# The last pair of a selective scan: which engine multiplies by C in steps 24 to 29, and when TensorE adds the products

## The chip, the cores and the metric

The kernel runs on one core of a Trainium2 chip. A core has TensorE (matmul), VectorE, ScalarE, GpSimd and SyncE, each with a program and a queue of its own; they meet at semaphores. In the profile's rows they are PE (and PEld for its weight loads), DVE, ACT, POOL and SP. The metric is the device time of one execution in microseconds; the time given is the median of several runs. All arithmetic is in 32-bit floats.

## The reference, cut to what matters

The reference is a chain of four residual blocks on a tensor of 4 x 256 tokens x 256 features: attention, a mixture of experts, a pair of Mamba blocks (one forward, one over the reversed sequence), and a feed-forward layer whose weights come from a table of 16 values. The change touches the selective scan inside the Mamba blocks:

```python
def step(h, inp):
    dt_t, B_t, C_t, x_t = inp
    dA = jnp.exp(dt_t[..., None] * A)
    h = dA * h + (dt_t * x_t)[..., None] * B_t[:, None, :]
    y = jnp.einsum('bds,bs->bd', h, C_t)
    return (h, y)
...
return jnp.swapaxes(ys, 0, 1) + xi * D
```

There are 512 channels `d` and 16 states `s` per direction. For each channel and state, `h` is a linear recurrence along time; the output is the sum over the 16 states of `h` times the row `C` of that state, plus `xi * D`. Behind the scan the sum is multiplied by `silu(z)` and goes through an output projection.

## The kernel before, in words

The scan is cut into four segments: two directions by two halves of the tokens (512 columns each). A segment has 64 steps, in two pairs of 32. A step `n` is one block of 128 channels and one state; its tile is 128 x 512. A pair alternates between two channel blocks: step `n` of a pair belongs to block `n % 2` and state `n // 2`. The last pair of all (`LASTPAIR`, number 7) belongs to the backward direction. Steps are called by their number within the pair, 0 to 31.

What a step needs, engine by engine:

- ScalarE writes `exp(dt * A)` into one of four PSUM banks (`da`, and `side` as the fourth), with a column of zeros where a sequence begins (L2252, L2253). It may write a bank again once its last reader is through: the product on VectorE, or the scan alone if the product is on GpSimd (`read`). In the second case the zero column stays and isn't written again.
- GpSimd makes `uB`, the product of `u = dt * x` with the row `B`, for two steps at a time (L2155), in a ring of three (`UPAIRS`).
- VectorE runs the recurrence as one TENSOR_TENSOR_SCAN. If the product of the step is VectorE's, the scan works in place in PSUM (L2370); if it is GpSimd's, it writes `hS` in SBUF, a ring of four (`HBUF`, L2367), since GpSimd can't read that bank, and waits until the product four GpSimd steps back is done.
- The product with `C` comes next. VectorE's is written to `hV` (L2270, ring `CBUF` of four) and is issued behind the scan of the following step. GpSimd's is written to `hP` (L2165, ring `PBUF` of three). GpSimd's loop over `r` makes `uB` for steps 2r and 2r+1 and behind it the products, if any are its own, of steps 2r-4 and 2r-3 (`LATE` is 4).
- TensorE adds each product into one of two banks `ya`, one per channel block. In the last pair an add is a 128 x 512 matmul with the identity as its weights (L2391; in the profile two rows per add, merged as x2); in the other pairs it is four 128 x 128 ones (L2395). `summed(pair)` writes out the order of the adds; TensorE waits in that order.
- SP brings the broadcast rows `B` and `C` (`rows_B`, `rows_C`) in rings of three and five; a slot of `rows_C` is loaded again once the products of the steps that read it are done on both engines.

`on_pool(n)` decides whose product it is: GpSimd's for steps 1, 3, 5, 8, 10, 12, 15, 17, 19, 22, 24 and 26 of each pair, VectorE's for the others. `pool_steps` and `vector_steps` count such steps up to `n`, and every engine's waits are built from these counts.

At the end of the last pair VectorE's program is: scan 31, products 30 and 31, three slices of `lut_l` (table work for the next layer, L2049), the gates of the two blocks (`sz = ya * sz`, L2282), five more slices of `lut_l`, and two additions of the output projection into `acc` (L2054). Gate 0 waits for VectorE's adds up to step 30 and for all of GpSimd's; gate 1 for all. TensorE's last eight matmul rows (L1642, output projection) start behind gate 0, and the additions into `acc` wait for them. Then a block ends for all engines, and the closing block (`finish`) begins with transposes of `acc` (L2570), matmuls with `w_out` (L2576) and statistics.

Three constants carry the pace: PSTEP is 32, STEPS is 256, and LATE is 4.

Of the kernel before, what the change touches and what calls it, by code (L numbers as in the profile page):

```python
# [1287 lines left out]
PSTEP = 2 * DS  # L1288
SSTEP = 2 * PSTEP
STEPS = NSEG * SSTEP  # L1290
# [3 lines left out]
LATE = 4  # L1294
# [32 lines left out]

def on_pool(n):

    return n % PSTEP % 7 in (1, 3, 5) and n % PSTEP < PSTEP - LATE  # L1330


def pool_steps(n):

    full, part = divmod(n, PSTEP)
    return full * sum(on_pool(i) for i in range(PSTEP)) + sum(on_pool(i) for i in range(part))


def vector_steps(n):
    return n - pool_steps(n)  # L1340
# [35 lines left out]
def summed(pair):  # L1376

    order = []
    for n in range(pair * PSTEP, (pair + 1) * PSTEP):
        if not on_pool(n):  # L1380
            order.append(n)
        if n - LATE >= pair * PSTEP and on_pool(n - LATE):
            order.append(n - LATE)
    return order

# [29 lines left out]
def mamba(c, g, dram, wt, ws, acc, hh, hl, xn, sc, first_weights):  # L1415
# [28 lines left out]
    with ExitStack() as ctx:  # L1444
# [305 lines left out]
        def copy_sum(e, pair, b):  # L1750

            last = (pair + 1) * PSTEP
            e.wait_ge(s_av, vector_steps(last - 1 + b))
            e.wait_ge(s_ap, pool_steps(last))
            if pair:
                e.wait_ge(s_yb, 2 * pair - 1 + b)
            e.activation(sc.yT[:, b, :], ya[b][:, :], ACT.Copy).then_inc(s_yt, 1)
# [345 lines left out]
        with nc.Block() as block:  # L2103
            @block.sync
            def _(e):

                for j in range(TOPK - 2, -1, -1):
                    load_rows(e, g, dram, 1, j)
                first_weights()
                mamba_weights(c, dram, "bm", ws[1])  # L2110
                rows = STEPS // 2
                row = lambda r, at: dram["bc"][at + r % DS:at + r % DS + 1, half_of(r // (SSTEP // 2))].broadcast_to([P, HALF])
                for i in range(rows + BEHIND):
                    if i < rows:
                        if i % (SSTEP // 2) == 0:
                            e.wait_ge(s_bc, 16 * (i // (SSTEP // 2) + 1))
                        if i >= BROWS:
                            e.wait_ge(s_ub, i - BROWS + 1)
                        e.dma_start(RB[:, i % BROWS, :], row(i, 0)).then_inc(s_rb[i % BROWS], 16)
                    r = i - BEHIND  # L2120
                    if r >= 0:
                        if r >= CROWS:
                            e.wait_ge(s_hv, vector_steps(2 * (r - CROWS) + 2))
                            e.wait_ge(s_hp, pool_steps(2 * (r - CROWS) + 2))
                        e.dma_start(RC[:, r % CROWS, :], row(r, DS)).then_inc(s_rc[r % CROWS], 16)
# [262 lines left out]
            def _(e):  # L2388
# [65 lines left out]
                for pair in range(STEPS // PSTEP):  # L2454
                    seg = pair // 2
                    if pair % 2 == 0:
                        side = Side(side_tensor(e, seg))

                    side.advance(pair % 2 * PSTEP + AHEAD)
                    if pair:  # L2460
                        for b in range(2):
                            sum_back(e, pair - 1, b)
                    begun = 0
                    for i, n in enumerate(summed(pair)):
                        if n % 2 == begun and begun < 2:

                            skip(e, pair, begun)
                            begun += 1
                        if on_pool(n):
                            k = pool_steps(n)  # L2470
                            e.wait_ge(s_hp, k + 1)
                            add(n, hP[:, k % PBUF, :], s_ap)
                        else:
                            k = vector_steps(n)
                            e.wait_ge(s_hv, k + 1)
                            add(n, hV[:, k % CBUF, :], s_av)
                        side.advance(pair % 2 * PSTEP + i + AHEAD)
                    if pair % 2:
                        side.finish()
# [450 lines left out]
```

## Time and profile before

| | |
|---|---|
| median of three runs | 910.43 us (909.53 to 913.22) |
| profiled execution: its own time | 914.38 us |
| profiled execution: span from first to last instruction | 912.7 us |
| mean granted TensorE clock | 0.942 of full speed |
| busy: TensorE, VectorE, ScalarE, GpSimd | 82%, 84%, 59%, 72% of the span |
| VectorE scans in place, L2370 | 145 on `da`, mean 1219 ns |
| VectorE products, L2270 | 145 on `da`, mean 666 ns |
| GpSimd `uB`, L2155 | 127, mean 2356 ns |
| GpSimd products, L2165 | 96, mean 1269 ns |

The profile is one execution, taken by the hardware profiler. A row of the timeline gives the start, the time of the instructions merged in it (xN is their count), the engine, the line, the operation and the tiles; in brackets stands the idle time just before, if there was any, and what ended it. On VectorE and GpSimd the rows overlap slightly: an instruction starts before the row of the one before has ended, so what an instruction costs its engine is the distance from start to start. The granted clock (PEclk) is 1.00 at 2.4 GHz and 0.50 at 1.2 GHz.

### The profile page before, as it was taken

The page shows a single profiled execution, that of the slowest core. Times are in us where ns is not written, and L with a number is a line of the kernel's source. Part 1 is how long each engine was busy: PE and PEld are TensorE (multiplying, and loading weights), DVE is VectorE, ACT ScalarE, POOL GpSimd, SP SyncE. Part 2 cuts the span into 40 slices and gives each one's busy share as a digit, 9 for nine tenths or more (in the row PEclk, how much of TensorE's full clock was granted, in tenths as well). Part 3 has the DMA queues.
Part 4 walks back from the last instruction along what each step waited for, and adds up shares of the span by engine and source line. Part 5 has one row for each costly group of instructions (what it writes and reads, how often), then busy time and mean ns, then how long its engine had stood idle before and what let it go on. Part 6 is the DMA issues. An engine that isn't in the chain of part 4 may idle for free. (4 is left out here: it accounts for less than half of the span.)

```text
span 912.7 us, 13487 instructions
## 1 busy us (share of the span) xinstructions
PE 752.2 (82%) x3802; PEld 490.7 (54%) x3802; DVE 769.1 (84%) x1265; ACT 540.2 (59%) x1299; POOL 654.5 (72%) x454
## 2 busy tenths in 40 slices
PE   4889978799999995887857688785979766877998
PEld 2566655366666663435544455454645444432786
DVE  3688866778889896879979999999999999999843
ACT  1588854544444442677688877677785775652332
POOL 3178853477778773239989999999999999994000
PEclk9899997899999997898989799999999988799999
DMA  4000009499879945316556555656556565552001
GB/s 118 1 1 1 0 1 339 175 413 367 299 271 350 332 149 187 97 51 175 155 144 200 168 139 156 199 148 172 142 167 189 160 167 162 160 157 53 1 1 47
DMA packets 67348, 141.77 MB, mean 155 GB/s; under 512 B 12689, under 2 KB 23313, under 8 KB 65105
## 3 DMA queue, kind: packets, MB, share of 16 engines
q1 hardware_dynamic: 56960, 118.14, 41.9%
q0 software_dynamic: 6048, 18.59, 5.7%
q10 hardware_dynamic: 4272, 4.26, 1.4%
q8 instruction: 28, 0.46, 0.2%
q14 instruction: 40, 0.32, 0.1%
HBM read 129.92 MB, written 11.04 MB: 154 GB/s over the span
## 5 line engine op out<-in xcount | busy, mean ns | idle before, releaser
L2155 POOL TENSOR_TENSOR uB<-u,rows_B 128x1024 f32<-128x1024 f32 x127 | 298.2, 2356 | 0.8 <-DVE side L2370 0.4
L2370 DVE TENSOR_TENSOR_SCAN da<-da,uB 128x512 f32<-128x512 f32 x145 | 174.9, 1219 | 11.9 <-ACT da L2253 10.1
L2395 PE MATMUL ya<-ident,hV 128*128 128x128 f32 x560 | 95.1, 299 | 52.3 <-DVE hV L2270 52.3
L2165 POOL TENSOR_TENSOR hP<-hS,rows_C 128x512 f32<-128x512 f32 x96 | 121.8, 1269 | 8.5 <-PE ya L2395 3.5
L2395 PEld LDWEIGHTS ya<-ident,hV 128*128 128x128 f32 x560 | 70.8, 152 | 103.0 <-DVE hV L2270 76.5
L2367 DVE TENSOR_TENSOR_SCAN hS<-da,uB 128x512 f32<-128x512 f32 x86 | 103.6, 1204 | 6.9 <-issue 3.4
L1250 PE MATMUL gups<-wring,xT 128*128 128x448 f32 x252 | 104.9, 539 | 0.0
L2270 DVE TENSOR_TENSOR hV<-da,rows_C 128x512 f32<-128x512 f32 x145 | 96.6, 666 | 0.6 <-DMA rows_C<-bc_rows 0.6
L1158 POOL DMA_INDIRECT xg<-x_rows,li x63 | 70.3, 1115 | 37.1 <-issue 16.4
L1165 POOL DMA_INDIRECT y_rows<-y,yi x63 | 71.0, 1127 | 22.4 <-issue 17.4
L2252 ACT ACTIVATE da<-zero 128x2 f32<-128x2 f32 x145 | 25.0, 172 | 102.7 <-DVE hV L2270 101.9
L1086 DVE SCALAR_TENSOR_TENSOR lutw<-eq,lutb,lutw 128x865 f32<-128x865 bf16 x75 | 83.4, 1112 | 0.0
L2253 ACT ACTIVATE da<-dt,fm_A 128x510 f32<-128x510 f32 x123 | 81.7, 674 | 0.0
L372 POOL TENSOR_TENSOR prob<-prob,ri 128x1024 f32<-128x1024 f32 x32 | 60.6, 1895 | 22.9 <-DVE ri L535 22.9
L2253 ACT ACTIVATE da<-dt,bm_A 128x510 f32<-128x510 f32 x108 | 71.6, 674 | 0.0
L606 ACT ACTIVATE prob<-sps,mx 128x256 f32<-128x256 f32 x128 | 59.0, 479 | 7.3 <-DVE mx L531 7.2
L1250 PEld LDWEIGHTS gups<-wring,xT 128*128 128x128 f32 x252 | 47.4, 189 | 26.8 <-issue 23.5
L2395 PEld LDWEIGHTS ya<-ident,hP 128*128 128x128 f32 x336 | 42.6, 146 | 22.4 <-issue 19.9
L2395 PE MATMUL ya<-ident,hP 128*128 128x128 f32 x336 | 52.7, 281 | 0.0
L897 ACT ACTIVATE y<-yps 128x256 f32<-128x256 f32 x63 | 24.2, 384 | 47.3 <-DMA y_rows<-y,yi 32.7
L531 DVE TENSOR_REDUCE mx<-sps 128x4 f32<-128x1024 f32 x32 | 39.1, 1221 | 13.6 <-PE sps L436 12.6
L1505 PE MATMUL side<-raw,conv_diag 128*128 128x512 f32 x72 | 37.2, 598 | 4.6 <-ACT side L1721 4.6
(434 smaller groups left out, 1733.3 us busy)
## 6 DMA issues: line engine op xcount, KB each, us to landing
rows_B<-bc_rows SPq DMA_DIRECT2D x128, 256.0 KB, 3.6
rows_C<-bc_rows SPq DMA_DIRECT2D x128, 256.0 KB, 4.4
wring<-in_moe_own SPq DMA_DIRECT2D x31, 704.0 KB, 6.3
wring<-in_moe_two SPq DMA_DIRECT2D x16, 1024.0 KB, 16.2
rows_sum<-y_rows SPq DMA_DIRECT2D x7, 512.0 KB, 6.0
lut_i<-in_lut_idx SPq DMA_DIRECT2D x1, 2160.0 KB, 8.5
x<-in_x SPq DMA_DIRECT2D x4, 256.0 KB, 3.7
x_rows<-xnw ACTq DMA_DIRECT2D x1, 1024.0 KB, 14.6
```

The lines of the kernel that those rows point to most:

```text
L372: e.tensor_tensor(prob[:, u % NP, :, :], prob[:, u % NP, :, :], ri[:, u, :].unsqueeze(2).broadcast_to([P, GROUPS, SEQ]), ALU.mult).then_in ...
L1086: e.scalar_tensor_tensor(part, eq[:, n % 4, 0:LCH], g.lutb[:, l:l + 1], part, ALU.mult, ALU.add).then_inc(s_ad, 1)
L1158: e.indirect_dma_start(xg[:, t % XG, :], None, dram["xs"], bass.IndirectOffsetOnAxis(ap=li[:, t:t + 1], axis=0)).then_inc(s_xg[t % XG], 16)
L1165: e.indirect_dma_start(dram["ys"], bass.IndirectOffsetOnAxis(ap=ri[:, t:t + 1], axis=0), y[:, t % YB, :], None).then_inc(s_sc[t % YB], 16)
L1250: mm = e.matmul(gups[:, t % 2, 0:BOTH], xT[:, t % 2, k * P:(k + 1) * P], both[k], start=k == 0, stop=k == KC - 1)
L2155: e.tensor_tensor(uB[:, r % UPAIRS, :, :], u[:, d:d + 2, :], RB[:, r % BROWS, :].unsqueeze(1).broadcast_to([P, 2, HALF]), ALU.mult).then_i ...
L2165: e.tensor_tensor(hP[:, k % PBUF, :], hS[:, k % HBUF, :], RC[:, row % CROWS, :], ALU.mult).then_inc(s_hp, 1)
L2253: e.activation(to[:, :, rest], by_seq(dt[:, d, :])[:, :, rest], ACT.Exp, scale=ws[seg // 2].A[:, d, r % DS:r % DS + 1]).then_inc(s_da, 2 i ...
L2270: e.tensor_tensor(hV[:, k % CBUF, :], states[BANK[n]][:, :], RC[:, r % CROWS, :], ALU.mult).then_inc(s_hv, 1)
L2367: e.tensor_tensor_scan(hS[:, k % HBUF, way], a[:, way], uB[:, r % UPAIRS, b, way], 0.0, ALU.mult, ALU.add).then_inc(s_sc, 1)
L2370: e.tensor_tensor_scan(a[:, way], a[:, way], uB[:, r % UPAIRS, b, way], 0.0, ALU.mult, ALU.add).then_inc(s_sc, 1)
L2395: mm = e.matmul(ya[n % 2][:, part], at[:, part], g.ident[:, :], start=False, stop=False, is_transpose=True, skip_group_check=True)
```

## The change

In the last pair, the products of steps 24 to 29 are all GpSimd's; VectorE keeps those of steps 30 and 31. So steps 25, 27, 28 and 29 change engine, and their scans write `hS`. `summed` now lets a product of GpSimd be added up to four places behind the last step of the pair, so that the order at the end of the last pair is 30, 26, 31, 27, 28, 29, where it was 30, 26, 31. The other seven pairs keep their assignment and their order. `pool_steps` now counts step by step, since the pairs are no longer alike.

```diff
 def on_pool(n):
 
-    return n % PSTEP % 7 in (1, 3, 5) and n % PSTEP < PSTEP - LATE
+    pair, m = divmod(n, PSTEP)
+    if pair == STEPS // PSTEP - 1 and m >= PSTEP - 2 * LATE:
+        return m < PSTEP - 2
+    return m % 7 in (1, 3, 5) and m < PSTEP - LATE
 
 
 def pool_steps(n):
 
-    full, part = divmod(n, PSTEP)
-    return full * sum(on_pool(i) for i in range(PSTEP)) + sum(on_pool(i) for i in range(part))
+    return sum(on_pool(i) for i in range(n))
...
 def summed(pair):
 
     order = []
-    for n in range(pair * PSTEP, (pair + 1) * PSTEP):
-        if not on_pool(n):
+    first = pair * PSTEP
+    for n in range(first, first + PSTEP + LATE):
+        if n < first + PSTEP and not on_pool(n):
             order.append(n)
-        if n - LATE >= pair * PSTEP and on_pool(n - LATE):
+        if first <= n - LATE < first + PSTEP and on_pool(n - LATE):
             order.append(n - LATE)
     return order
```

## Rows read from the trace of the kernel before

**Rows 1.** The chain that ended last, in order of time: start, us, what.

```profile
843.08 0.04 issue
843.13 1.94 PE fo_t L2570 x16
845.07 3.47 PE fo_z L2576 x16
...
848.63 0.49 DVE x L2621
```

**Rows 2.** Timeline of VectorE, tail of the scan: start, us, instruction.

```profile
825.81 0.67 DVE L2270 TENSOR_TENSOR hV<-da,rows_C 128x512 f32<-128x512 f32 x1
826.39 1.22 DVE L2370 TENSOR_TENSOR_SCAN side<-side,uB 128x512 f32<-128x512 f32 x1
827.71 1.23 DVE L2370 TENSOR_TENSOR_SCAN da<-da,uB 128x512 f32<-128x512 f32 x1
...
831.24 1.23 DVE L2370 TENSOR_TENSOR_SCAN da<-da,uB 128x512 f32<-128x512 f32 x1
...
832.97 1.22 DVE L2370 TENSOR_TENSOR_SCAN side<-side,uB 128x512 f32<-128x512 f32 x1
834.10 0.67 DVE L2270 TENSOR_TENSOR hV<-da,rows_C 128x512 f32<-128x512 f32 x1
...
835.28 1.97 DVE L2049 TENSOR_TENSOR lut_l<-lutw,lut_h 128x540 fp32r<-128x540 f32 x3
837.18 1.28 DVE L2282 TENSOR_TENSOR sz<-ya,sz 128x512 f32<-128x512 f32 x2
838.38 3.23 DVE L2049 TENSOR_TENSOR lut_l<-lutw,lut_h 128x540 fp32r<-128x540 f32 x5
841.53 1.28 DVE L2054 TENSOR_TENSOR acc<-side,acc 128x512 f32<-128x512 f32 x2
```

**Rows 3.** Timeline of GpSimd, its last `uB` tiles and the product between them.

```profile
825.27 2.34 POOL L2155 TENSOR_TENSOR uB<-u,rows_B 128x1024 f32<-128x1024 f32 x1
827.58 1.26 POOL L2165 TENSOR_TENSOR hP<-hS,rows_C 128x512 f32<-128x512 f32 x1
828.80 2.34 POOL L2155 TENSOR_TENSOR uB<-u,rows_B 128x1024 f32<-128x1024 f32 x1
```

**Rows 4.** Timeline of TensorE, tail of the scan.

```profile
832.26 1.02 PE L2391 MATMUL ya<-hP,ident 128*128 128x512 f32 x2
...
834.83 1.12 PE L2391 MATMUL ya<-hV,ident 128*128 128x512 f32 x2 [0.59 <-DVE hV L2270]
835.79 1.02 PE L2391 MATMUL ya<-hP,ident 128*128 128x512 f32 x2
836.65 1.02 PE L2391 MATMUL ya<-hV,ident 128*128 128x512 f32 x2
837.91 3.70 PE L1642 MATMUL side<-sz,w_o 128*128 128x512 f32 x8 [0.24 <-DVE sz L2282]
```

**Rows 5.** Timeline of TensorE: rows elsewhere in the scan that follow idle time.

```profile
418.96 0.80 PE L1482 MATMUL side<-hh,wh_in 128*128 128x512 f32 x1 [3.50 <-ACT raw L1705]
...
471.19 1.97 PE L1764 MATMUL ya<-ident,y_turned 128*128 128x128 f32 x8 [5.43 <-ACT y_turned L1757]
...
775.35 0.82 PE L2395 MATMUL ya<-ident,hV 128*128 128x128 f32 x4 [2.33 <-DVE hV L2270]
```

**Rows 6.** Stretches of time: busy time of each engine, then PEclk, DMA share, GB/s.

```profile
418.00:419.00 1.00, 0.04 (x1) 0.04 (x1) 1.00 (x2) 0.97 (x3) 1.00 (x2) 0.50 0.43 127
424.00:425.00 1.00, 1.00 (x8) 0.82 (x7) 0.39 (x2) 0.96 (x2) 1.00 (x2) 0.93 0.69 139
...
475.00:476.00 1.00, 1.00 (x10) 1.00 (x9) 1.00 (x2) 0.21 (x1) 1.00 (x1) 0.83 0.00 0
785.00:786.00 1.00, 1.00 (x6) 1.00 (x5) 1.00 (x3) 0.64 (x3) 1.00 (x2) 0.53 0.85 301
822.00:836.00 14.00, 9.36 (x20) 3.31 (x20) 13.90 (x17) 3.57 (x8) 10.37 (x6) 1.00 0.33 79
```

**Rows 7.** Timeline of TensorE: a 128x512 pair and the next instruction, near 784 us.

```profile
783.12 1.91 PE L1620 MATMUL side<-sz,w_o 128*128 128x512 f32 x2
784.83 1.06 PE L2395 MATMUL ya<-ident,hV 128*128 128x128 f32 x4
```

## Prediction

> **What bounds the kernel now.** I read the chain that ended last first. It reaches back only to 843.1 us, where the closing block starts, because a barrier stands there; so the chain does not say what ends the scan, and that has to be read from the engines' timelines just ahead of it. The closing block itself is untouched. What can move is the moment at which it begins, and that is set by VectorE's last two additions into `acc` (841.53 plus 1.28 us) [rows 1, 2].
>
> Next I read VectorE's timeline over the tail of the scan. Steps are counted here within the last pair, 0 to 31. The scan of step 28 is the row at 827.71, of step 30 the row at 831.24, of step 31 the row at 832.97; the product of step 30, issued behind the scan of step 31, is the row at 834.10; then come three table slices, the two gates at 837.18, five table slices, and the additions [rows 2]. One sees an engine without a hole, so VectorE looks like the bound, and taking work from it looks like a gain.
>
> GpSimd's timeline shows the other half. Its `uB` for steps 28 and 29 ends at 825.27 + 2.34 = 827.61 and scan 28 starts at 827.71; its `uB` for steps 30 and 31 ends at 828.80 + 2.34 = 831.14 and scan 30 starts at 831.24 [rows 2, 3]. Both scans start 0.10 us behind GpSimd. The two engines are level here: whatever is put in front of the last `uB` delays scan 30 at once.
>
> Last I read TensorE's timeline. It adds products into `ya` in the order written out by `summed`: the product of step 24 was ready at 827.58 + 1.26 = 828.84, yet its add is the row at 832.26, behind VectorE's 27 and 28 [rows 3, 4]. At the end the order is 30, 26, 31. An add is one pair of rows: 0.96 us for one that follows a wait (834.83 to 835.79), 0.86 us for one that follows another add (835.79 to 836.65), and the last one's rows end 1.02 us after its start [rows 4]. So three adds stand behind the product of step 30.
>
> **The change, part by part.** *Taken from VectorE:* the products of steps 25, 27, 28 and 29, each worth 0.58 us of its time (825.81 to 826.39) [rows 2], 4 x 0.58 = 2.3 us. *Given to GpSimd:* the same four at 1.22 us each (827.58 to 828.80) [rows 3]. GpSimd's program puts products of steps 2r-4 and 2r-3 behind `uB` of 2r, so the product of 25 lands between the product of 24 and the last `uB`, and 26 to 29 all come behind that `uB`.
>
> *Scan 28 and 29.* The new products of GpSimd read from `hS`, a ring of four. Scan 28 now writes `hS` and must wait for product 24, which ends at 828.84, so it starts near 828.94 instead of 827.71; scan 29 waits for product 25 in the same way (828.80 + 1.26 = 830.06, start about 830.16). By themselves these two would let scan 30 run at about 831.3, that is, where it is now. I cost them at nothing, because the next wait covers them.
>
> *Scan 30.* The last `uB` starts at 828.80 + 1.22 = 830.02 and ends at 832.36; scan 30 starts at 832.46, 1.22 us later than before. Scan 31 follows 1.13 us behind (the pitch from 832.97 to 834.10) at 833.59, and the product of step 30 at 834.72 [rows 2, 3]. That is 0.62 us later than 834.10: of VectorE's 2.3 us nothing is left, since they turn into waits for GpSimd.
>
> *The adds.* By the new `summed` the end of TensorE's order is 22, 24, 25, then 30, 26, 31, 27, 28, 29. Six adds stand behind the product of step 30 instead of three, and 26 and 27, ready on GpSimd at about 833.6 and 834.8, cannot go ahead of 30. Add 30 starts 0.73 us behind its product's start (834.10 to 834.83) [rows 2, 4], at 835.45; then 0.96 + 4 x 0.86 = 4.40 us to the start of the sixth, 839.85, and 1.02 us more to its end, 840.87. GpSimd isn't late for this: product 28 ends near 836.05, and product 29, held by the ring of three `hP` until add 26 is done at about 837.4, ends near 838.8, a microsecond before its add.
>
> *The gates.* Both engines' sums must be complete for gate 0 (it waits for all of GpSimd's adds). From the end of a matmul to the VectorE instruction that waits for it take 0.10 us (845.07 + 3.47 = 848.54, then 848.63) [rows 1]. Gate 0 starts at 840.97 instead of 837.18: **+3.8 us at the full clock**. The three table slices in front of it are finished by about 837.9, so they no longer hide the adds. Behind the gates nothing changes: the eight output matmuls start 0.73 us after gate 0 (837.18 to 837.91) and hide the five remaining table slices (838.38 plus 3.23 us) as now, and the additions follow [rows 2, 4]. The whole shift arrives at the closing block.
>
> *The clock.* Between add 25, over at about 831.1, and add 30 at 835.45, TensorE has 4.4 us with nothing to do, after a thin stretch in which it adds only 22, 24 and 25. In the kernel before, the tail never has such a hole and the granted clock of 822 to 836 is 1.00, that is 2.4 GHz [rows 6]. Elsewhere in the scan, holes of 3.50 us (before 418.96) and 5.43 us (before 471.19) leave TensorE at 0.50, that is 1.2 GHz [rows 5, 6]. The stretch at the lower level ends at 424.14 (clock 0.93 in the row from 424 to 425, so 0.14 us of it low) and at 475.34 (0.83, so 0.34 us low): 5.2 and 4.2 us after work began again [rows 5, 6]. At the lower level a 128x512 pair takes 1.71 us (783.12 to the next at 784.83) where an add takes 0.86 [rows 4, 7], so half of such a stretch is lost: 2.6 or 2.1 us. Bounds are 0 (no fall) and 6 x 0.86 = 5.2 us (all six adds low). A hole of 4.4 us lies between the two measured ones, so I take their middle, **+2.3 us**.
>
> The Trainium skill (TensorE: Matmul & The Clock Gate, section HAM oscillation) warns that idle gaps between bursts of matmuls drop the array to its lower clock, so that the next burst starts cold; it speaks against this change. By it the sum is +6.1 us, by a clock that holds it is +3.8 us. The trace agrees with it at the two holes named.
>
> *The rest at nothing.* ScalarE skips two zero fills (the banks of steps 29 and 31 keep their zero column), off the path. SP's last reload of `rows_C` waits for products of steps 20 and 21, which stay where they were. The earlier pairs keep their order. The number of adds and matmuls is the same.
>
> **Sum.** The profiled execution takes 914.38 us (span 912.7 and 1.7 around it): 914.38 + 3.8 + 2.3 = 920.5. The median of the runs is 910.43, 0.4% lower; carried over as a difference, 910.43 + 6.1 = **916.5 us**, +0.67%. What a measurement of this kernel can tell from no change is about 0.5%, 4.55 us.
>
> **The rivals.** *The clock holds.* Only the order of adds costs: 910.43 + 3.8 = 914.2 (+0.42%). For it speaks that three adds still run between 825.5 and 831.1; against it, that both holes of comparable length have a low clock behind them [rows 5, 6]. Chance 0.18.
>
> *The clock stays low longer.* After the hole of 2.33 us before 775.35 the clock is low until 785.94 (0.53 in the row from 785 to 786), 10.6 us, because the work that follows comes with waits [rows 5, 6]. If it stays low for all six adds, 3.8 + 5.2 = 9.0 us, 919.4. Against it: here the six adds come without a wait between them. Chance 0.10.
>
> *Not slower: VectorE's time is what counts.* If GpSimd had stood 1.2 us or more ahead of scan 30, and TensorE took 26 and 27 while it waits, VectorE's 2.3 us would shorten the end: 910.43 - 2.3 = 908.1 (-0.26%). The point that decides is the margin of the last `uB` before scan 30; it is 0.10 us by the rows [rows 2, 3], and TensorE's add of 24 shows that a ready product waits its turn [rows 3, 4]. Chance 0.06.
>
> *The forecast* has 0.66, with a range of its own from 3.8 + 1.7 to 3.8 + 2.9, 915.9 to 917.1.
>
> **How the numbers follow.** Slower by over 0.5%: the forecast and the longer low clock, 0.66 + 0.10 = 0.76. Within 0.5%: the clock that holds and most of the last rival, 0.18 + 0.04 = 0.22. Faster: 0.02. The range runs from just under the clock that holds, 913.4, to just over the longest low clock, 919.8, so that it holds the cases on both sides of the forecast and part of the scatter of the runs.
>
> **What the profile after would show.** VectorE: waits of over a microsecond ahead of the scans of steps 28 and 30, scan 30 about 1.2 us later relative to the `uB` of steps 28 and 29, and some 5 us of idle ahead of the gates, released by TensorE's `ya`. GpSimd: four products in a row at the end, 1.22 us apart but for the last. TensorE: a hole of over 4 us, then six adds back to back, the first of them 1.7 us apart and a granted clock of 0.50 that returns to 1.00 before the last. I am wrong if the six adds run 0.86 us apart (then the clock held), if the last `uB` does not delay scan 30, or if the gates do not wait for TensorE at all.

## The result and the profile after

The changed kernel takes 917.87 us (median of 27 runs) where the kernel before takes 912.39 us (27 runs). The ratio of the means is 1.0069, with a 95% interval from 1.0051 to 1.0087: 6.3 us slower, between 4.7 and 7.9 (the medians differ by 5.5). 916.5 us and +0.67% were forecast. The forecast shift of 6.1 us lies in the interval; the forecast time is 1.4 us low. It was built on a median of three runs, 910.43 us, and that of the 27 runs is 2.0 us higher.

The two profiled executions differ by less, 912.7 and 916.4 us of span, because the part ahead of the change, the same program in both, happened to take 2.70 us less in the second. So the tail has to be read from a common point. I take the start of scan 24, the last scan ahead of the first product that changes engine. In the kernel before it is this row of VectorE's timeline:

```profile
821.85 1.22 DVE L2367 TENSOR_TENSOR_SCAN hS<-da,uB 128x512 f32<-128x512 f32 x1 [0.59 <-ACT da L2253]
```

With the change it starts at 819.15. VectorE's timeline after, to be held against [rows 2] (lines of the code are three higher):

```profile
819.15 1.22 DVE L2370 TENSOR_TENSOR_SCAN hS<-da,uB 128x512 f32<-128x512 f32 x1 [0.59 <-ACT da L2256]
...
826.26 2.45 DVE L2370 TENSOR_TENSOR_SCAN hS<-da,uB 128x512 f32<-128x512 f32 x2 [1.94 <-POOL hP L2168]
829.75 1.23 DVE L2373 TENSOR_TENSOR_SCAN da<-da,uB 128x512 f32<-128x512 f32 x1 [1.05 <-POOL uB L2158]
...
832.01 0.67 DVE L2273 TENSOR_TENSOR hV<-da,rows_C 128x512 f32<-128x512 f32 x1
...
833.19 1.97 DVE L2052 TENSOR_TENSOR lut_l<-lutw,lut_h 128x540 fp32r<-128x540 f32 x3
840.89 1.29 DVE L2285 TENSOR_TENSOR sz<-ya,sz 128x512 f32<-128x512 f32 x2 [5.73 <-issue]
```

One sees three waits where there were none: scan 28 waits for GpSimd's `hP`, scan 30 for its last `uB`, and the gates for 5.73 us. The row calls this last wait "issue", which names no releaser; gate 0 starts 0.09 us behind the end of TensorE's last add (840.80, below), as a gate that waits for the adds would. From scan 24 to gate 0 it was 837.18 - 821.85 = 15.33 us; it is 840.89 - 819.15 = 21.74 us, 6.41 more. From gate 0 to the end of the span it is 75.5 us in both. So everything that was lost was lost in this stretch.

GpSimd, against [rows 3]:

```profile
824.87 2.48 POOL L2168 TENSOR_TENSOR hP<-hS,rows_C 128x512 f32<-128x512 f32 x2
827.32 2.33 POOL L2158 TENSOR_TENSOR uB<-u,rows_B 128x1024 f32<-128x1024 f32 x1
829.62 3.70 POOL L2168 TENSOR_TENSOR hP<-hS,rows_C 128x512 f32<-128x512 f32 x3
836.69 1.26 POOL L2168 TENSOR_TENSOR hP<-hS,rows_C 128x512 f32<-128x512 f32 x1 [3.37 <-PE ya L2394]
```

Two products stand in front of the last `uB`, three behind it, and the fourth, of step 29, waits 3.37 us for an add to free its buffer in the ring of three; it ends at 837.95.

TensorE, against [rows 4]:

```profile
826.18 2.88 PE L2394 MATMUL ya<-hP,ident 128*128 128x512 f32 x4 [2.33 <-POOL hP L2168]
832.74 2.08 PE L2394 MATMUL ya<-hV,ident 128*128 128x512 f32 x2 [3.68 <-DVE hV L2273]
834.60 1.92 PE L2394 MATMUL ya<-hP,ident 128*128 128x512 f32 x2
836.31 1.91 PE L2394 MATMUL ya<-hV,ident 128*128 128x512 f32 x2
838.02 2.78 PE L2394 MATMUL ya<-hP,ident 128*128 128x512 f32 x6
841.64 3.70 PE L1645 MATMUL side<-sz,w_o 128*128 128x512 f32 x8 [0.84 <-DVE sz L2285]
```

The granted clock in three stretches of it (third number from the right):

```profile
827.00:828.00 1.00, 0.90 (x2) 0.30 (x2) 1.00 (x2) 0.00 (x0) 1.00 (x2) 0.93 0.00 0
828.00:829.00 1.00, 1.00 (x2) 0.00 (x0) 0.70 (x1) 0.00 (x0) 1.00 (x1) 0.50 0.02 8
838.00:839.00 1.00, 1.00 (x4) 0.50 (x3) 0.00 (x0) 0.00 (x0) 0.00 (x0) 0.95 0.00 0
```

The adds of 30, 26 and 31 start 1.86, 1.71 and 1.71 us apart, at 1.2 GHz; the last three (x6) take 2.78 us together, at 2.4 GHz. The clock fell at about 827.9 and rose at about 838.1, 5.4 us after add 30 began. From add 30 to the end of the sixth add it is 840.80 - 832.74 = 8.06 us, where 5.42 was worked out for the full clock: 2.64 us are the clock's.

### The profile page after: what moved, and what is told of

Its sections match the earlier page's. It is cut to its first block and busy times, and to the rows that moved or that the text cites. A ratio compares the mean times of both kernels' runs of the same rounds, so it can differ in the third digit from the quotient of the medians.

```text
span 916.4 us, 13487 instructions
## 1 busy us (share of the span) xinstructions
PE 760.6 (83%) x3802; PEld 495.9 (54%) x3802; DVE 766.9 (84%) x1261; ACT 538.7 (59%) x1297; POOL 661.5 (72%) x458
## 5 line engine op out<-in xcount | busy, mean ns | idle before, releaser
L2373 DVE TENSOR_TENSOR_SCAN da<-da,uB 128x512 f32<-128x512 f32 x142 | 171.1, 1218 | 12.0 <-ACT da L2256 9.4
L2398 PE MATMUL ya<-ident,hV 128*128 128x128 f32 x560 | 97.7, 306 | 48.4 <-DVE hV L2273 48.3
L2168 POOL TENSOR_TENSOR hP<-hS,rows_C 128x512 f32<-128x512 f32 x100 | 127.1, 1272 | 10.3 <-PE ya L2394 3.4
L2398 PEld LDWEIGHTS ya<-ident,hV 128*128 128x128 f32 x560 | 72.8, 156 | 99.9 <-DVE hV L2273 73.0
L2370 DVE TENSOR_TENSOR_SCAN hS<-da,uB 128x512 f32<-128x512 f32 x89 | 107.0, 1203 | 7.7 <-issue 2.1
L2273 DVE TENSOR_TENSOR hV<-da,rows_C 128x512 f32<-128x512 f32 x142 | 94.5, 665 | 0.7 <-DMA rows_C<-bc_rows 0.6
L1158 POOL DMA_INDIRECT xg<-x_rows,li x63 | 67.8, 1077 | 37.0 <-issue 13.7
L1165 POOL DMA_INDIRECT y_rows<-y,yi x63 | 75.1, 1192 | 21.2 <-issue 17.4
L2398 PE MATMUL ya<-ident,hP 128*128 128x128 f32 x336 | 54.8, 289 | 0.0
```

Source lines behind the costliest of these rows:

```text
L1158: e.indirect_dma_start(xg[:, t % XG, :], None, dram["xs"], bass.IndirectOffsetOnAxis(ap=li[:, t:t + 1], axis=0)).then_inc(s_xg[t % XG], 16)
L1165: e.indirect_dma_start(dram["ys"], bass.IndirectOffsetOnAxis(ap=ri[:, t:t + 1], axis=0), y[:, t % YB, :], None).then_inc(s_sc[t % YB], 16)
L2168: e.tensor_tensor(hP[:, k % PBUF, :], hS[:, k % HBUF, :], RC[:, row % CROWS, :], ALU.mult).then_inc(s_hp, 1)
L2273: e.tensor_tensor(hV[:, k % CBUF, :], states[BANK[n]][:, :], RC[:, r % CROWS, :], ALU.mult).then_inc(s_hv, 1)
L2370: e.tensor_tensor_scan(hS[:, k % HBUF, way], a[:, way], uB[:, r % UPAIRS, b, way], 0.0, ALU.mult, ALU.add).then_inc(s_sc, 1)
L2373: e.tensor_tensor_scan(a[:, way], a[:, way], uB[:, r % UPAIRS, b, way], 0.0, ALU.mult, ALU.add).then_inc(s_sc, 1)
```

## The experiments

The theory (A): the adds that stand behind the product of step 30, and the low clock that TensorE's hole brings them, set the gates. The rival (B): GpSimd is late, by its `uB` and its four products, and sets them whatever TensorE does. All runs are read from the start of scan 24 to the start of gate 0; the two columns of times below are in us, from one profiled execution each. The ratio is that of the whole kernel.

| run | scan 24 to product 30 | to gate 0 | ratio to before (95%) |
|---|---|---|---|
| before | 12.25 | 15.33 | 1 |
| the change | 12.86 | 21.74 | 1.0069 (1.0051 to 1.0087) |
| change, order of adds by readiness | 12.86 | 19.13 | 1.0055 (1.0033 to 1.0077) |
| change, holes filled | 12.87 | 19.11 | 1.0037 (1.0014 to 1.0060) |
| change, both | 12.87 | 17.67 | 1.0018 (0.9993 to 1.0042) |
| change, 25 back to VectorE | 11.65 | 19.51 | 1.0054 (1.0025 to 1.0083) |
| before, add of 27 held | 12.25 | 21.44 | 1.0068 (1.0043 to 1.0092) |
| before, held and filled | 12.27 | 18.51 | 1.0041 (1.0019 to 1.0063) |
| only 28 and 29 to GpSimd | 11.65 | 14.74 | 0.9978 (0.9953 to 1.0002) |

What the tail of each profile gains or loses against 15.33 us lies within the interval of that run's ratio (6.41 us are 0.70%, 2.34 us are 0.26%). But the intervals of neighbouring runs overlap: the times bear the tails out, and the finer differences between the runs rest on the traces.

**Order of the adds.** The edit, in `summed`:

```diff
             order.append(n - LATE)
+    if pair == LASTPAIR:
+        order[-6:] = [first + m for m in (26, 27, 30, 31, 28, 29)]
     return order
```

> The changed kernel with one edit: the end of TensorE's order is 26, 27, 30, 31, 28, 29 (the order in which the products become ready) in place of 30, 26, 31, 27, 28, 29. Read from the start of scan 24 to the start of gate 0, which was 15.33 us before and is 21.74 us with the change. Theory A (the adds that stand behind the product of step 30, and the low clock that the hole ahead of them brings, set the gates): the hole shrinks from 4.4 to about 2.5 us, and of the six adds four stand behind product 30; 17.7 us if the clock holds, up to 19.9 us if it falls, so 2 to 4 us less than with the change. Theory B (GpSimd is what is late: its last uB and its four last products, 29 at the end, set the gates whatever TensorE's order is): no change, 21.7 us. Whole kernel by A: +0.25 to +0.5% against before; by B: +0.7%.

From scan 24 (822.78) to gate 0 (841.91) it took 19.13 us, 2.61 less than with the change: A, and the half of its range where the clock falls. VectorE, then TensorE:

```profile
822.78 1.22 DVE L2372 TENSOR_TENSOR_SCAN hS<-da,uB 128x512 f32<-128x512 f32 x1 [0.60 <-ACT da L2258]
...
836.83 3.19 DVE L2054 TENSOR_TENSOR lut_l<-lutw,lut_h 128x540 fp32r<-128x540 f32 x3
841.91 1.29 DVE L2287 TENSOR_TENSOR sz<-ya,sz 128x512 f32<-128x512 f32 x2 [1.90 <-issue]
```

```profile
834.56 3.78 PE L2396 MATMUL ya<-hP,ident 128*128 128x512 f32 x4 [1.84 <-POOL hP L2170]
838.13 1.97 PE L2396 MATMUL ya<-hV,ident 128*128 128x512 f32 x4
839.94 1.88 PE L2396 MATMUL ya<-hP,ident 128*128 128x512 f32 x4
```

Adds 26 and 27 (x4, 3.78 us) start before product 30 is ready and run at the low clock; the clock is full again from about 838.3, so that the other four run at it but for the start of the first (the granted clock is 0.50 from 837 to 838, 0.85 in the next microsecond, then 1.00). The whole kernel, at 1.0055, lies above the 0.25 to 0.5% that A gave, with an interval that reaches into it.

**The holes filled.** The edit, in TensorE's loop over the adds; the matmuls add zeros to a bank that is being summed:

```diff
                         side.advance(pair % 2 * PSTEP + i + AHEAD)
+                        if pair == LASTPAIR:
+                            for _ in range({22: 2, 25: 4}.get(n % PSTEP, 0)):
+                                e.matmul(LB[0].rearrange("p (a q) -> p a q", q=P), g.ident[:, :],
+                                         g.zero[:, 0:P].unsqueeze(1).broadcast_to([P, HALF // P, P]), start=False,
+                                         stop=False, skip_group_check=True)
```

> The changed kernel with TensorE's holes filled: six matmuls of 128x512 with an operand of zeros are added to a bank that is being summed, two behind add 22 and four behind add 25, so that they change no sum and are over before product 30 is ready. The order of the adds stays. From scan 24 to gate 0: theory A has two terms, and this one takes the clock away and leaves the order, so 15.33 + 3.8 = 19.1 us, 2.6 less than with the change, with the six adds 0.86 us apart and a granted clock of 1.00. If the clock costs nothing here (the adds wait for GpSimd in any case, theory B): 21.7 us. Whole kernel by A: +0.4% against before; by B: +0.7%.

834.98 - 815.87 = 19.11 us, to the number. VectorE and TensorE:

```profile
815.87 1.22 DVE L2370 TENSOR_TENSOR_SCAN hS<-da,uB 128x512 f32<-128x512 f32 x1 [0.59 <-ACT da L2256]
...
834.98 1.29 DVE L2285 TENSOR_TENSOR sz<-ya,sz 128x512 f32<-128x512 f32 x2 [3.07 <-issue]
```

```profile
825.10 3.60 PE L2483 MATMUL side<-zero_rows,ident 128*128 128x512 f32 x8
829.47 1.13 PE L2394 MATMUL ya<-hV,ident 128*128 128x512 f32 x2 [0.77 <-DVE hV L2273]
830.43 1.02 PE L2394 MATMUL ya<-hP,ident 128*128 128x512 f32 x2
831.29 1.02 PE L2394 MATMUL ya<-hV,ident 128*128 128x512 f32 x2
832.15 2.74 PE L2394 MATMUL ya<-hP,ident 128*128 128x512 f32 x6
```

More work on TensorE, and the tail is shorter: the adds run 0.86 us apart behind the first, the granted clock is 1.00 throughout the tail, and 2.63 us come back. Product 30 comes when it did (12.87 us behind scan 24), so this is the clock's term by itself, with the order of the adds left as it was. Two of the stretches:

```profile
827.00:828.00 1.00, 1.00 (x3) 0.39 (x3) 1.00 (x2) 0.00 (x0) 1.00 (x2) 1.00 0.00 0
...
832.00:833.00 1.00, 1.00 (x3) 0.38 (x2) 0.00 (x0) 0.00 (x0) 1.00 (x1) 1.00 0.00 0
```

**25 back to VectorE.** The edit, in `on_pool`:

```diff
-        return m < PSTEP - 2
+        return m < PSTEP - 2 and m != PSTEP - 7
```

> The changed kernel with the product of step 25 given back to VectorE, so that nothing stands in front of GpSimd's last uB that wasn't there before; 27, 28 and 29 stay with GpSimd, and the end of TensorE's order stays 30, 26, 31, 27, 28, 29. The last uB and scan 30 come 1.2 us earlier, as before. From scan 24 to gate 0 by theory A (six adds behind product 30, behind a hole): 21.74 - 1.2 = 20.5 us, still 5 us above the kernel before. By theory B (the late uB is what costs): back to about 15.3 to 16.5 us. Whole kernel by A: +0.55% against before; by B: at most +0.1%.

```profile
821.85 1.22 DVE L2370 TENSOR_TENSOR_SCAN hS<-da,uB 128x512 f32<-128x512 f32 x1 [0.60 <-ACT da L2256]
...
831.25 1.23 DVE L2373 TENSOR_TENSOR_SCAN da<-da,uB 128x512 f32<-128x512 f32 x1 [1.05 <-POOL uB L2158]
...
841.36 1.29 DVE L2285 TENSOR_TENSOR sz<-ya,sz 128x512 f32<-128x512 f32 x2 [4.69 <-issue]
```

Scan 30 is back where it was (831.25; it was 831.24), product 30 comes 1.21 us earlier than with the change, and the gates still wait: 19.51 us. So the late `uB` alone does not explain the loss, which is against B. A's number was 20.5, one too much. TensorE shows why:

```profile
834.23 2.08 PE L2394 MATMUL ya<-hV,ident 128*128 128x512 f32 x2 [4.21 <-DVE hV L2273]
836.10 1.73 PE L2394 MATMUL ya<-hP,ident 128*128 128x512 f32 x2
837.67 1.02 PE L2394 MATMUL ya<-hV,ident 128*128 128x512 f32 x2
```

```profile
834.00:835.00 1.00, 0.77 (x1) 0.50 (x2) 1.00 (x3) 0.00 (x0) 0.82 (x1) 0.55 0.00 0
```

The hole is longer (4.21 us), but the clock fell only as add 30 began (0.55 from 834 to 835, so at about 834.1), and was full again from the third add on: about 1.6 us lost in place of 2.6 (add 30 starts 12.38 us behind scan 24; 12.38 + 4.40 + 1.02 + 0.10 = 17.9 would be the gate at the full clock). So the longer hole had the lower price here. With the change the clock had been low for 4.9 us when add 30 began (827.9 to 832.74), and it stayed low for another 5.4; here it was low for about 3.4 us in all (834.1 to 837.5), most of the first two adds among them.

**The kernel before, its adds held.** The edit, on TensorE:

```diff
-                            e.wait_ge(s_hv, k + 1)
+                            e.wait_ge(s_hv, vector_steps(STEPS - 1) if n == STEPS - 5 else k + 1)
```

> The kernel before, its products on the same engines and its adds in the same order, with one edit: TensorE starts the add of step 27 only when the product of step 30 is ready. So seven adds (27, 28, 24, 29, 30, 26, 31) stand behind product 30, after a hole of about 6 us; gate 0 waits for the sixth. Nothing changes on GpSimd. From scan 24 to gate 0 by theory A: 15.33 + 3.2 with the full clock, and 2.1 to 2.6 more for the low one, so 20.6 to 21.1 us. By theory B: no change, 15.3 us. Whole kernel by A: +0.55 to +0.65% against before; by B: the same.

Nothing was moved to GpSimd, and the tail took 839.98 - 818.54 = 21.44 us, 0.3 above A's range. The loss against the kernel before, 6.11 us, is nearly all that the change costs (6.41). The granted clock fell at about 827.7, within the hole, and stayed at 0.50 until about 837.5:

```profile
818.54 1.22 DVE L2367 TENSOR_TENSOR_SCAN hS<-da,uB 128x512 f32<-128x512 f32 x1 [0.59 <-ACT da L2253]
...
839.98 1.49 DVE L2282 TENSOR_TENSOR sz<-ya,sz 128x512 f32<-128x512 f32 x2 [3.72 <-PE ya L2391]
```

```profile
831.52 3.78 PE L2391 MATMUL ya<-hV,ident 128*128 128x512 f32 x4 [6.30 <-DVE hV L2270]
```

**Held and filled.** The same, with six matmuls of zeros behind add 22.

> The kernel before with the add of step 27 held until product 30 is ready, as in the run that held it, and six matmuls with zeros in the hole, behind add 22. From scan 24 to gate 0, which was 15.33 us before and 21.44 with the hole left empty: theory A says 15.33 + 3.2 = 18.5 us for the adds that queue up, with a granted clock of 1.00; the 2.9 us above that were the clock. If the clock is not what made the difference: 21.4 us. Whole kernel by A: +0.35% against before, otherwise +0.65%.

```profile
815.81 1.22 DVE L2367 TENSOR_TENSOR_SCAN hS<-da,uB 128x512 f32<-128x512 f32 x1 [0.60 <-ACT da L2253]
...
834.32 1.49 DVE L2282 TENSOR_TENSOR sz<-ya,sz 128x512 f32<-128x512 f32 x2 [1.71 <-PE ya L2391]
```

18.51 us, as A said, with the clock at 1.00. So the queue of adds is worth 3.2 us here and the clock 2.9. Holding the adds also kept VectorE's product 31 waiting for a free `hV`, 2.22 us in the run before and 1.27 in this one. That isn't what set the gates: the table slices behind it were done 3.72 and 1.71 us before gate 0 began.

**Order and filling together.** The first two edits, with two matmuls of zeros behind add 22 and two behind add 25.

> The changed kernel with both edits: TensorE's order ends 26, 27, 30, 31, 28, 29, and four matmuls with zeros fill its holes (two behind add 22, two behind add 25). From scan 24 to gate 0 theory A leaves only GpSimd's share: the products of 26 and 27 come late enough that the six adds run from 8.3 us behind the end of product 24's row to the end of add 29; 15.33 + 2.35 = 17.7 us, 4.0 less than with the change and 1.4 less than with either edit alone. If order and clock are two names for one loss, the second edit adds nothing: 19.1 us. The three table slices run beside GpSimd's products here, as they did when only the order was changed, where they took 3.19 us in place of 1.97; the same length is expected again, ending before gate 0. Whole kernel: +0.25% against before.

```profile
815.99 1.22 DVE L2372 TENSOR_TENSOR_SCAN hS<-da,uB 128x512 f32<-128x512 f32 x1 [0.60 <-ACT da L2258]
...
830.05 3.21 DVE L2054 TENSOR_TENSOR lut_l<-lutw,lut_h 128x540 fp32r<-128x540 f32 x3
833.66 1.29 DVE L2287 TENSOR_TENSOR sz<-ya,sz 128x512 f32<-128x512 f32 x2 [0.40 <-issue]
```

17.67 us: the two edits are two losses and not one. Together they take back 4.07 of the 6.41 us. How the 4.07 are split depends on which edit comes first: the clock is worth 2.63 with the old order (21.74 - 19.11) and 1.46 with the new one (19.13 - 17.67), the order 1.44 at the full clock (19.11 - 17.67) and 2.61 with the holes left empty (21.74 - 19.13).

2.34 us stay (17.67 - 15.33). GpSimd's four products, then TensorE's six adds:

```profile
826.47 4.94 POOL L2170 TENSOR_TENSOR hP<-hS,rows_C 128x512 f32<-128x512 f32 x4
```

```profile
827.78 2.35 PE L2396 MATMUL ya<-hP,ident 128*128 128x512 f32 x4 [0.69 <-POOL hP L2170]
829.97 1.88 PE L2396 MATMUL ya<-hV,ident 128*128 128x512 f32 x4
831.68 1.88 PE L2396 MATMUL ya<-hP,ident 128*128 128x512 f32 x4
```

Product 27 is through at 826.47 + 1.23 + 1.26 = 828.96, its add starts at 829.00, and from there TensorE adds 27, 30, 31, 28 and 29 without a pause, to 833.56, 0.10 us before gate 0. With TensorE busy all that time, another order of these five would end no sooner. So B has a share: two products come late, behind the late `uB`. But it is not B as it was stated, since GpSimd's last product is ready at 831.41 and waits some 1.1 us for its add (831.68 + 0.86 = 832.54). That the late products are the cause of all of the 2.34 us is read from these rows; no run shows it by itself.

**Only 28 and 29 to GpSimd.** The edits, in `on_pool` and `summed`:

```diff
-        return m < PSTEP - 2
+        return m in (24, 26, 28, 29)
...
             order.append(n - LATE)
+    if pair == LASTPAIR:
+        order[-6:] = [first + m for m in (24, 26, 28, 30, 29, 31)]
     return order
```

> A version meant to have the gain without the loss: of the last pair GpSimd takes 24 and 26 as before and of the late steps only 28 and 29, whose products come behind its last uB; 25 and 27 stay with VectorE, so nothing new stands in front of that uB and TensorE has no long hole. The adds end in the order 24, 26, 28, 30, 29, 31. By theory A scan 30 starts when it did before, product 30 comes 0.6 us earlier (no product of step 29 ahead of scan 31), three adds stand behind it, and gate 0 moves from 15.33 to about 14.8 us behind scan 24, with the clock at 1.00. That is 0.06% of the kernel, below what the times can show: the same within their interval. By theory B two more products of GpSimd delay the gates: 2 x 1.22 us, 17.8 us.

```profile
818.61 1.22 DVE L2372 TENSOR_TENSOR_SCAN hS<-da,uB 128x512 f32<-128x512 f32 x1 [0.59 <-ACT da L2258]
...
828.01 1.23 DVE L2375 TENSOR_TENSOR_SCAN da<-da,uB 128x512 f32<-128x512 f32 x1 [0.62 <-POOL uB L2160]
...
833.35 1.49 DVE L2287 TENSOR_TENSOR sz<-ya,sz 128x512 f32<-128x512 f32 x2
```

14.74 us, 0.59 less than before, with the clock at 1.00: here the two products that come behind the last `uB` cost nothing, as TensorE takes them about when they become ready. The time, 908.87 us against 911.65 (0.9978, 0.9953 to 1.0002), is lower than the profile's 0.59 us explains, and its interval touches 1; that it beats the kernel before is not shown by the times.

## Where the prediction was right and where it was not

*Scan 28 and 29 held by the ring.* Yes: 1.94 us of wait on `hP`, hidden behind the next wait.

*Scan 30 1.2 us later.* From the end of the `uB` of steps 28 and 29 (822.57 + 2.34 = 824.91) to scan 30 it is 4.84 us; it was 3.63 (831.24 - 827.61): 1.21, forecast 1.22. Product 30: 12.86 us behind scan 24, where it was 12.25: 0.61, forecast 0.62.

*Six adds behind product 30: +3.8 us at the full clock.* The run with the holes filled gives 19.11 - 15.33 = 3.78. The step is right as a sum. As a cause it was told too simply: the prediction put it down to the adds behind product 30 and said that GpSimd isn't late for this. The best order tried still leaves 2.34 of it, with product 27 late from GpSimd and five adds behind it; only 1.44 is the order.

*The clock: +2.3 us.* The term was sized too low by 0.3: 2.63, the upper one of the two measured prices it was taken between. And the fall was put in the wrong place. I had the hole between add 25 and add 30 bring it, 4.4 us long; the clock was down at 827.9 already, behind the 2.33 us of idle ahead of add 24, so that add 25 ran slowly and the hole measured 3.68. That the price still came out near is in part luck: [rows 5] had a hole of 2.33 us with a low clock behind it too, but the prediction used it only for the rival of the longer low clock and looked for no hole ahead of add 24. The rule of the Trainium skill that was weighed (TensorE: Matmul & The Clock Gate, section HAM oscillation) is borne out in its direction: the adds behind the idle stretch start at the low clock, and filling the holes holds it at 1.00. The other runs give 1.5 us (19.13 - 17.67), 1.6 (25 back to VectorE) and 2.9 (21.44 - 18.51), so one price for a fall doesn't hold for all of them.

*The cover.* The gates waited 5.73 us, forecast some 5; the timeline lists that wait as issue, though, and not under `ya`. Everything behind gate 0 moved as one.

*The rivals.* A clock that holds would have given 914.2; it was priced rightly, as the filled run shows, but did not happen. A clock that stays low for all six adds did not happen either: three ran at each level. Nor did VectorE's time count: the last `uB` delayed scan 30, as the margin of 0.10 us said. The run with only 28 and 29 moved, in which nothing new stands in front of that `uB`, gained 0.59 us of the 2.3 that this rival offered.

*The range.* 917.87 us lies in the stated range, 913.4 to 919.8, but above the forecast's own, 915.9 to 917.1. The tail is only 0.3 us longer than forecast (6.41 against 6.1, the clock's term); what takes the time out of the narrow range is the kernel before, whose median came out 2.0 us higher.

## What to carry to other kernels

Work taken from an engine that looks full brought nothing here, as the engine that took it stood 0.10 us ahead of the next thing that everybody waits for; look at what will stand in front of that, and put the moved work behind it. Where one engine consumes in a written order, the order should follow the moment at which each item becomes ready under the new assignment. And a consumer that is starved before a final burst can pay twice, as TensorE did here: count the burst, and the low clock at which it may start.

## What the runs showed that was not expected

Three table slices of VectorE (`lut_l`, both operands in SBUF) take 1.97 us in the kernel before, where GpSimd is done by then, and 3.19 and 3.21 us in the two runs in which GpSimd's fourth product ran beside them. In the first of these GpSimd was busy until 838.17, 1.34 us into the slices, which lost 1.22; GpSimd lost nothing (four products in 4.92 us, 1.22 apart and 1.26 for the last). This delay did not set the gates, which began 1.90 and 0.40 us behind the slices:

```profile
833.25 4.92 POOL L2170 TENSOR_TENSOR hP<-hS,rows_C 128x512 f32<-128x512 f32 x4
```

The Trainium skill (SBUF — State Buffer, section SBUF: two separate sides) says that a VectorE instruction with two SBUF inputs and a GpSimd instruction that reads SBUF share a pair of ports under a lock, so that whichever starts second waits for the first to finish. The loss of 1.22 us, nearly one product's length, agrees; no run here tests it. The scans, with one operand in PSUM, show nothing of it: scan 31 takes 1.21 us beside GpSimd's products in that run, and 1.22 in the kernel before, behind them.
